# Gated attention and a mixture of eight experts: stores of later experts' weights in six pieces over five tiles, reloads piece by piece

## What was changed

Stores: each split place p >= 4 goes out in six stores of one piece instead of three of two pieces, each with a semaphore of its own. They are issued at tiles 5(p+1) - 5 + j: piece 0 at j=0, 1 at j=1, 2 and 3 at j=2, 4 and 5 at j=3, where before pairs went out at j=4 of the period before, then j=0 and j=1. ScalarE's next split into the fifth buffer waits for the store of its own piece, not for all before its first piece. Reloads: the wait for the landed reload, which stood behind the four transfers of a place, now stands behind each transfer, inside the loop.

```diff
-PUTS = 3
+PUT_AT = {0: (0,), 1: (1,), 2: (2, 3), 3: (4, 5)}
...
-        s_whi, s_wlo, s_wput, s_there = sem("s_whi"), sem("s_wlo"), sem("s_wput"), sem("s_there")
+        s_whi, s_wlo, s_there = sem("s_whi"), sem("s_wlo"), sem("s_there")
+        s_wput = [sem(f"s_wput{i}") for i in range(PIECES)]
...
                 for c in range(RELOADS):
                     sp.dma_start(W2[:, n % SLOTS, :, c * step_:(c + 1) * step_],
                                  wsp[n - SLOTS, :, :, c * step_:(c + 1) * step_]).then_inc(s_there, 16)
-                sp.wait_ge(s_there, 16 * RELOADS * (n + 1))
+                    sp.wait_ge(s_there, 16 * (RELOADS * n + c + 1))
...
                 last = sp.value_load(tile_end_i[0:1, n - SLOTS:n - SLOTS + 1], min_val=0, max_val=NT)
-                sp.wait_ge(s_wput, 16 * PUTS * (n - SLOTS + 1))
+                for c in range(PIECES):
+                    sp.wait_ge(s_wput[c], 16 * (n - SLOTS + 1))
                 sp.wait_ge(s_down, last + 1)
...
-            def put_pieces(p, some):
-
-                cols = slice(some[0] * PCOL, (some[-1] + 1) * PCOL)
-                pool.wait_ge(s_wlo, p * PIECES + some[-1] + 1)
-                pool.dma_start(wsp[p - SLOTS, :, :, cols], W2[:, SLOTS, :, cols]).then_inc(s_wput, 16)
+            def put_piece(p, c):
+
+                pool.wait_ge(s_wlo, p * PIECES + c + 1)
+                pool.dma_start(wsp[p - SLOTS, :, :, piece_cols(c)], W2[:, SLOTS, :, piece_cols(c)]).then_inc(s_wput[c], 16)
...
                     if done + 1 < E:
                         for c in FREE_AT[j]:
                             next_raw(done + 1, c)
-                    if done >= SLOTS:
-                        put_pieces(done, FREE_AT[j])
+                if j in PUT_AT and SLOTS <= p - 1 < E:
+                    for c in PUT_AT[j]:
+                        put_piece(p - 1, c)
...
                     act.wait_ge(s_esc, p + 1)
                     if p == 0:
                         act.wait_ge(s_pv, H * (B - 1))
-                    if p > SLOTS:
-                        act.wait_ge(s_wput, 16 * PUTS * (p - SLOTS))
+                if p > SLOTS:
+                    act.wait_ge(s_wput[c], 16 * (p - SLOTS))
```

## The program it belongs to

```python
x = x + tanh(g_xattn) * xattn(ctx_1024, layernorm(x), mask, ...)      # 32 sequences, 112 queries, 375 keys + 112
x = x + tanh(g_ffn) * ffn(layernorm(x), ...)                          # 3584 tokens, 8 experts, each token takes 2

def ffn_all(x, ...):
    bids = sigmoid(x @ conf_w.T + conf_b) * wealth
    top_bids, selected = top_k(bids, 2)
    combine = sum(one_hot(selected, 8) * softmax(top_bids)[..., None], axis=2)
    expert(gw, uw, dw) = (silu(x @ gw.T) * (x @ uw.T)) @ dw.T         # 256 -> 1024 -> 256
    return sum over experts of expert_out * combine
```

## The kernel as it stood

| | |
|---|---|
| median of 3 runs | 1436.77 us (1435.43 to 1438.32) |
| profiled execution, its own time | 1435.85 us |
| its span in the profile | 1434.3 us |
| PE busy | 1351.1 us (94%) |
| DVE / ACT / POOL busy | 1023.5 (71%) / 934.8 (65%) / 488.2 us (34%) |
| granted clock, mean | 0.989 |
| chain that ended last | PE 70%, DVE 10%, ACT 6%, issue 6%, DMA 5% |
| stores `split_experts<-W` (POOLq) | x12, 1024.0 KB, 10.0 us to landing |
| reloads `W<-split_experts` (SPq) | x16, 768.0 KB, 7.9 us to landing |

### One profiled run, no edit

The page is one execution under the profiler, slowest core; times in us unless marked ns, Lnnn a source line. Parts: engine busy times, 40 slices in busy tenths (PEclk is TensorE's granted clock), DMA queues, the critical chain, the costliest instruction groups (busy, mean ns, idle before and its releaser), DMA issues.

```text
span 1434.3 us, 41525 instructions
## 1 busy us (share of the span) xinstructions
PE 1351.1 (94%) x13880; PEld 969.2 (68%) x13880; DVE 1023.5 (71%) x2528; ACT 934.8 (65%) x1932; POOL 488.2 (34%) x659
## 2 busy tenths in 40 slices
PE   2999999999999999999999979999999999999996
PEld 1466666666666666666665657688878778887784
DVE  4688888888888888888888776566556654444442
ACT  5687878787787878878787765566656663333331
POOL 4423322433433334334333143433344333222221
PEclk9999999999999999999999979999999999999998
DMA  4010101111111111111112146433376753112461
GB/s 119 27 42 26 42 23 29 52 40 49 34 53 30 41 46 39 49 33 53 31 33 96 41 129 196 107 98 93 98 211 178 228 152 94 31 31 35 120 203 16
DMA packets 56913, 109.26 MB, mean 76 GB/s; under 512 B 10832, under 2 KB 34768, under 8 KB 56720
## 3 DMA queue, kind: packets, MB, share of 16 engines
q0 software_dynamic: 23712, 55.71, 15.2%
q1 hardware_dynamic: 32160, 49.86, 11.2%
q10 hardware_dynamic: 848, 1.07, 0.3%
HBM read 69.16 MB, written 37.45 MB: 74 GB/s over the span
## 4 chain that ended last, share of the span: by engine, by line
PE 70%; DVE 10%; ACT 6%; issue 6%; DMA 5%; SPq 1%; POOL 1%; POOLq 0%; DVEq 0%; ACTq 0%
PE fP L1542 19%; PE yP L1542 10%; PE uP L1542 10%; PE gP L1542 10%; PE simP L1590 5%; PE ptP L1600 4%; PE tP L1542 3%; PE oP L1542 3%; DVE ms L1036 3%; DVE pT L1042 2%; DMA out<-ysb,xt 2%; PE aP L1773 2%; DVE ao L1054 1%; ACT z L732 1%; PE fP L1558 1%
## 5 line engine op out<-in xcount | busy, mean ns | idle before, releaser
L1542 PE MATMUL fP<-zTs,ws 128*128 128x112 f16 (+1 forms) x1536 | 220.3, 294 | 8.7 <-DVE zTs L1378 5.3
L1542 PE MATMUL fP<-ws,zTs 128*128 128x512 f16 x768 | 186.8, 379 | 0.5 <-DVE kT L1026 0.2
L1036 DVE CUSTOM_DVE_ANT_0 ms<-simP,madd,sim_undo 112x488 f32<-112x488 f32 x256 | 183.9, 720 | 3.3 <-PE simP L1590 1.3
L769 ACT ACTIVATE pr<-ms,nmax 112x488 f32<-112x488 f32 x256 | 179.0, 699 | 3.3 <-DVE nmax L1036 0.5
L1042 DVE SCALAR_TENSOR_TENSOR pT<-ptP,pT 122x448 f16<-122x448 f32 x256 | 157.8, 616 | 28.0 <-ACT pT L776 27.3
L1542 PEld LDWEIGHTS fP<-zTs,ws 128*128 128x128 f16 x1536 | 109.8, 99 | 99.7 <-issue 34.9
L1542 PE MATMUL yP<-W,aT 128*128 (+1 forms) x1512 | 175.4, 273 | 1.8 <-DVE aT L1414 1.8
L1542 PEld LDWEIGHTS yP<-W,aT 128*128 128x128 f16 x1512 | 147.6, 98 | 32.8 <-issue 2.5
L1408 DVE SCALAR_TENSOR_TENSOR act_h<-uP,consts,sg 128x512 f32<-128x512 f32 x126 | 94.5, 750 | 103.1 <-ACT sg L899 102.7
L776 ACT ACTIVATE pT<-ptP 122x448 f16<-122x448 f32 x256 | 137.8, 538 | 40.8 <-PE ptP L1600 39.7
L899 ACT ACTIVATE sg<-gP,consts 128x512 f32<-128x512 f32 x126 | 86.5, 686 | 114.6 <-PE uP L1542 114.4
(11 more groups left out here) (233 smaller groups left out, 2496.2 us busy)
## 6 DMA issues: line engine op xcount, KB each, us to landing
raw<-wffn POOLq DMA_DIRECT2D x36, 512.0 KB, 6.9
split_experts<-W POOLq DMA_DIRECT2D x12, 1024.0 KB, 10.0
W<-split_experts SPq DMA_DIRECT2D x16, 768.0 KB, 7.9
xc<-ctxt SPq DMA_DIRECT2D x32, 375.0 KB
xt<-routed_rows POOLq DMA_DIRECT2D x63, 129.0 KB, 2.4
raw<-wffn SPq DMA_DIRECT2D x12, 512.0 KB, 9.5
routed_rows<-padrows SPq DMA_DIRECT2D x8, 645.0 KB, 7.9
xl<-x SPq DMA_DIRECT2D x32, 112.0 KB
```

What stands on the lines that cost most here:

```text
L769: nc.scalar.activation(pr[h % 2][:, :], ms[h % 2][:, :], ACT.Exp, bias=nmax[p][:, h:h + 1], scale=-1.0, accum_out=rsum[p][:, h:h + 1]).the ...
L1036: nc.vector.tensor_tensor_reduce(out=ms[h % 2][:, :], in0=simP[h % 2][0:S, 0:NK], in1=madd[p][:, :], scale=sim_undo[0:S, 0:1], scalar=3.0e ...
L1542: last = nc.tensor.matmul(o, lhs(k, a), rhs(k, c), start=n == 0, stop=n == len(todo) - 1)
```

## Expected

The prediction took TensorE to bound the kernel where the stores run and the serial reload of places 6 and 7 to delay the end: 1436.8 + 17.2 + 1 = 1455 us, 8 in 10 between 1446 and 1461.

## On the chip

Slower: a run takes 0.99% more time than it did.

| | before | after |
|---|---|---|
| median | 1436.19 us | 1450.6 us (1447.27 to 1452.35) |
| ratio, with its 95% interval | | 1.0099 [1.0084, 1.0114] |
| span in the profile | 1434.3 us | 1449.1 us |
| PE busy | 1351.1 us | 1354.8 us |
| granted clock, mean | 0.989 | 0.985 |

What follows compares the result with a forecast made beforehand.

Steps and rivals of the forecast that it cites:

- TensorE was the limit where the stores run: From about 1040 to 1200 us TensorE was said to bound the kernel, busy 97.27 of 100 us.
- smaller, later stores would change the time by nothing, give or take 2 us: Six smaller, later stores, about 1040 to 1200 us: no byte saved, effect on TensorE put at zero, give or take 2 us.
- tile 60 is place 6's and tile 61 place 7's: Near the end, TensorE first uses place 6 at tile 60 (1390.68 us) and place 7 at tile 61 (1399.36 us).
- only 0.3 us of room were left: Before the change, place 7's last transfer lands at 1399.1 us and TensorE comes to tile 61 at 1399.36 us.
- a place takes 21.5 us, two in a row 43.0 us: Reloads of places 6 and 7: four lone transfers take 20.8 us, with restarts 21.5 us per place, place 7 following place 6.
- 0.3 us per restart: In the serial reload, each restart after a wait was said to add some 0.3 us to lone transfers of about 5.2 us.
- the two places form one chain: SyncE finishes place 6 before beginning place 7, so place 6 lands at 1395.1 us and place 7 at 1416.6 us.
- idling would cost 1 us more by the clock: After the stalls at the end the clock can be low, costing tiles of 8.7 us another 1 us or so.
- 17.2 for the chain: Place 7 lands 17.2 us behind 1399.36 us, when TensorE wants tile 61; place 6's 4 us stall lies inside it.

## Review

### Why the prediction was right in its main mechanism and 4 us too high

**The main cause.** The change put a wait behind each of the four transfers that reload a place, and that wait is the loss: with this line alone moved in the kernel before, it took 1452.23 us, 16.8 us more (ratio 1.0117 [1.0094, 1.0139]); with the stores alone changed it took 1434.98 us, the same as before (0.9999 [0.9987, 1.0011]). In flight together, the four transfers landed within about 12.5 us; one after the other they take 20.3 to 20.5 us. Before, place 7, the last one, landed only 0.3 us ahead of TensorE's first tile with it; after, TensorE stood 3.06 us for place 6 and 11.28 us for place 7.

**That TensorE was the limit where the stores run, and smaller, later stores would change the time by nothing, give or take 2 us.** Right for the stores by themselves, but as a balance of two things that the prediction did not name. With the stores alone changed, ScalarE's waits for the fp32 pieces fell from 25.7 to 12.5 us; against it, ScalarE now waited up to 6.0 us for the store of one piece, which ran beside the four reload transfers of place 4 and took 10.3 us to land. TensorE was busy 79.94 us instead of 77.48 between 1040 and 1120 us, and 78.01 instead of 78.69 between 1120 and 1200 us. In the full change place 4's transfers go one at a time, the store landed after 5.9 us, and that wait was 1.9 us. There TensorE was busy 99.84 us of the 100 from 1080 to 1180 us instead of 97.27, and TensorE reached the end of place 2, where place 6's reload can begin, 2.8 us earlier (1370.79 instead of 1373.6 us). The prediction has this term as zero.

That the stores cause the 2.8 us is likely and not shown, since each kernel has one profile. Place 2 ended at 1369.0 to 1370.8 us in the three kernels that had the new stores and place 4 reloaded piece by piece, and at 1372.5 to 1374.3 us in the five others. But the last group of matmuls of one of the second stage's first tiles already started anywhere from 873.6 to 876.1 us in these eight, before any of these stores ran. The medians can't tell either: the full change has a ratio of 1.0099 [1.0084, 1.0114], the kernel with the old stores and the wait behind each transfer 1.0117 [1.0094, 1.0139].

**That tile 60 is place 6's and tile 61 place 7's, and that only 0.3 us of room were left.** Right. TensorE stood at just these two tiles, 3.06 and 11.28 us, each until the place's fourth transfer landed:

```profile
1391.15 1.11 PE L1775 MATMUL aP<-ident,act_h 128*128 128x128 f32 x4 [3.06 <-DMA W<-split_experts]
...
1412.56 1.12 PE L1775 MATMUL aP<-ident,act_h 128*128 128x128 f32 x4 [11.28 <-DMA W<-split_experts]
```

**That a place takes 21.5 us, two in a row 43.0 us.** Slightly high: 20.3 and 20.5 us, 41.8 us from the start of place 6's reload to the release of tile 61, with 0.9 us between the places. The first transfer of a place took 5.9 to 6.1 us, the later ones 4.6 to 5.1 us; the prediction used 5.2 us and 0.3 us per restart. The 5.2 us was the first of four transfers in flight together, so it was not the time of a lone one, and that it came within 0.2 us of their mean (5.1 us) is in part luck. The 0.3 us stood in no row: from one landing to the next issue the trace has 0.01 to 0.02 us. And four transfers with three such restarts would be 21.7 us, not 21.5. That the two places form one chain was right: with the wait behind every transfer for place 7 alone the kernel took 1444.05 us, 8.7 us more than before instead of 14.4, so place 6's slower reload costs the rest although its own stall lies inside the wait for place 7. The kind of cost is shown by halving the transfers' size: with eight of 384 KB per place it took 1472.9 us, at 3.5 us each, so some 2.3 us of each transfer don't depend on its bytes and are paid in full when nothing else is in flight. The Trainium skill, "DMA: Bandwidth & Descriptors", section "Anatomy of one DMA — SWDGE (gpsimd) path", fits a transfer as about 2.0 us fixed plus bytes over 436 GB/s. As an estimate that gives 3.8 us for 768 KB and 2.9 us for 384 KB; the runs measured 4.7 and 3.5 us, on SyncE's queue. The fixed part agrees roughly, the part by bytes is slower here, and the measurement decides.

**That idling would cost 1 us more by the clock.** Too low at its point. Before the stalls the clock was 1.00; in the 5 us around the end of the long stall it was 0.50, which is 1.2 GHz, and in the next 0.71. From tile 61's first transposes to the start of its last group of matmuls TensorE took 8.5 us (1412.56 to 1421.08), against 6.7 us for the same tile before (1399.36 to 1406.02). So the end comes 1.9 us later by it. The tile behind the first stall lost 1.3 us too (7.3 against 6.0 us), but this lies inside the wait for place 7 and costs nothing. The Trainium skill, "TensorE: Matmul & The Clock Gate", section "What's actually happening", has the gate give either half or all of 2.4 GHz; these rows allow it: the 5 us at 0.71 lie between 5 us at 0.50 and 5 us at 1.00, and can be a mean over both levels.

**The sum.** Predicted: 17.2 for the chain, 1 for the clock, 0 for the stores, 18.2 us. In the traces: the chain from the start of place 6's reload to tile 61 takes 41.8 us instead of 25.8 us (1373.6 to 1399.36 before), 16.0 more; the clock 1.9; the earlier start -2.8; together 15.1. What follows tile 61's last group of matmuls took 0.3 us less, which gives the 14.8 us between the two spans; the medians are 14.4 us apart. The forecast was 4.4 us too high: 2.8 us by the earlier start, which is the term mis-sized most, and 1.2 us by the chain, while the clock term was 0.9 us too low; the rest is the tiles behind tile 61, the median of before (1436.8 when the forecast was made, 1436.19 later) and the difference between spans and medians.

**What stays open.** Whether the stores give the 2.8 us, and how much of the shorter waits for the fp32 pieces comes from the stores' new tiles and how much from their size: with single pieces at the old tiles these waits were 20.3 us and the kernel took 1435.18 us, which can't be told from the kernel before or from the one with the stores alone changed.

### What to carry to other kernels

Put one wait behind a group of transfers that are only used together; a wait behind each pays each one's fixed time, here some 2.3 us by the estimate above, and gains nothing here, as TensorE waits for all four of them. Before judging such a wait by its average room, look for the last instances: in the kernel before, place 5's tile (59) began 22.7 us after its weights had landed and place 4's (58) over 200 us after, and the wait cost nothing there; place 7's room was 0.3 us, and the wait for places 6 and 7 cost some 15 us. A split of one group of transfers may still be worth it where it stands aside for others: with the serial reload for places 4 and 5 alone the kernel took 1432.97 us, 0.2% under before (0.998 [0.9969, 0.9991]).

### What the runs showed of the hardware that was not expected

A 512 KB store issued beside four reload transfers of 768 KB landed after 10.3 us and held up ScalarE's split by 6.0 us; beside the same transfers issued one at a time it landed after 5.9 us and held the split up by 1.9 us. Both came out again when only the reload's waits were moved: 10.3 and 5.9 us with places 4 to 6 in flight together, 6.2 and 2.2 us with places 4 and 5 one at a time.

The time of a lone 768 KB transfer is not quite constant. In the changed kernel the first one of places 6 and 7 took 5.9 and 6.1 us, where the following ones took 4.6 to 5.1 us. With the wait behind each transfer and the old stores the two first ones took 5.4 and 5.1 us, and with places 4 and 5 alone reloaded one at a time, place 5's second transfer was issued 4.7 us after its first. So being first does not by itself cost a microsecond; what does is open.
